# Routing moved into the attention stage of a fused attention and mixture-of-experts kernel, with the first group's maxima in two halves

**Profiler page.** One profiled execution on the slowest core, in us unless ns is written; L12 is line 12 of the kernel. 1 busy time (PEld: TensorE's weight loads), 2 busy tenths in 40 slices (PEclk: granted clock), 3 DMA queues, 4 the chain that ended last, 5 costly groups with the idle time before them and its releaser, 6 DMA issues.

```text
span 962.1 us, 15975 instructions
## 1 busy us (share of the span) xinstructions
PE 845.0 (88%) x4786; PEld 409.1 (43%) x4786; DVE 601.8 (63%) x1881; ACT 536.8 (56%) x1271; POOL 406.1 (42%) x494
## 2 busy tenths in 40 slices
PE   5998067898699999999999999999999898999876
PEld 4887011222244444444444444444444333343333
DVE  6774668777365656656566565566656577777324
ACT  6884000666355555555556556555555556666664
POOL 4543154875243434343332434343343234434453
PEclk9998555999899999999999999999999999999999
DMA  7999950041617162351716144171612436653353
GB/s 226 339 279 253 153 143 2 3 78 24 78 45 104 42 102 59 67 84 45 105 51 99 51 77 79 46 105 46 99 51 62 110 108 135 151 126 103 107 165 110
DMA packets 101251, 98.93 MB, mean 103 GB/s; under 512 B 39968, under 2 KB 80160, under 8 KB 101168
## 3 DMA queue, kind: packets, MB, share of 16 engines
q1 hardware_dynamic: 92176, 78.89, 38.5%
q0 software_dynamic: 8992, 19.03, 7.8%
HBM read 63.00 MB, written 34.48 MB: 101 GB/s over the span
## 4 chain that ended last, share of the span: by engine, by line
PE 61%; DMA 7%; ACT 6%; DVE 5%; issue 4%; SPq 2%; POOL 1%; DVEq 0%; POOLq 0%; ACTq 0%
PE ps_gu L1123 14%; PE ps_o L1106 13%; PE ps_s L1092 11%; PE ps_ring L1066 10%; PE ps_gu L1137 7%; DMA we<-heads_scratch 3%; ACT prob L923 3%; PE ps_ring L1076 2%; DVE masked_out L944 2%; PE ps_x L1116 2%; PE ps_x L1131 1%; PE ps_gu L1172 1%; DMA ids<-slots_scratch 1%; DVE neg_max L942 1%; DMA slots_scratch<-pairs,slot 1%
## 5 line engine op out<-in xcount | busy, mean ns | idle before, releaser
L923 ACT ACTIVATE prob<-ps_s 128x512 f32<-128x512 f32 (+3 forms) x768 | 361.3, 495 | 319.4 <-PE ps_s L1092 316.2
L944 DVE CUSTOM_DVE_ANT_0 masked_out<-ps_ring,mask_b 128x256 bf16<-128x256 f32 (+3 forms) x512 | 231.8, 488 | 133.9 <-PE ps_ring L1066 125.2
L1092 PE MATMUL ps_s<-q_stack,k_stack 99*128 99x512 bf16 (+3 forms) x768 | 249.8, 334 | 27.4 <-ACT prob L923 21.3
L1066 PE MATMUL ps_ring<-k_stack,q_stack 96*128 96x512 bf16 (+3 forms) x768 | 237.7, 344 | 31.2 <-PEq L396 18.8
L942 DVE TENSOR_REDUCE neg_max<-ps_ring 128x1 f32<-128x512 f32 x256 | 171.3, 688 | 82.0 <-PE ps_ring L1066 75.2
L1106 PE MATMUL ps_o<-prob,v_ext 128*32 128x512 f32 (+3 forms) x1536 | 165.6, 504 | 0.0
L1123 PE MATMUL ps_gu<-we,sx 128*128 x288 | 151.1, 606 | 2.9 <-ACT sx L869 2.9
L1092 PEld LDWEIGHTS ps_s<-q_stack,k_stack 99*128 99x128 bf16 x768 | 74.1, 97 | 175.6 <-ACT prob L923 122.9
L846 POOL TENSOR_SCALAR_AFFINE_SELECT prob<-prob 128x512 f32<-128x512 f32 x128 | 81.1, 639 | 136.5 <-ACT prob L923 135.9
L800 POOL DMA_INDIRECT y_scratch<-slot_out,ids x72 | 72.0, 1000 | 126.5 <-ACT slot_out L886 81.9
L1066 PEld LDWEIGHTS ps_ring<-k_stack,q_stack 96*128 96x128 bf16 x768 | 71.6, 99 | 123.4 <-DVE neg_max L942 36.3
(11 more groups left out here) (156 smaller groups left out, 990.6 us busy)
## 6 DMA issues: line engine op xcount, KB each, us to landing
parts_scratch<-part SPq DMA_DIRECT2D x32, 384.0 KB, 4.2
q_stack<-parts_scratch SPq DMA_DIRECT2D x96, 128.0 KB, 6.0
k_stack<-parts_scratch SPq DMA_DIRECT2D x96, 128.0 KB, 6.5
we<-y_scratch SPq DMA_DIRECT2D x32, 256.0 KB, 2.8
we<-in_x SPq DMA_DIRECT2D x8, 512.0 KB, 4.8
xn_scratch<-we SPq DMA_DIRECT2D x8, 512.0 KB, 5.8
we<-in_x SPq DMA_DIRECT2D x32, 128.0 KB, 2.2
out<-we SPq DMA_DIRECT2D x32, 128.0 KB, 1.7
```

Source lines behind the costliest of these rows:

```text
L923: nc.scalar.activation(prob[:, s % P_SETS, h, :w], ps_s[:, U % S_BANKS, :w], ACT.Exp, scale=SCALE).then_inc(exp_done, 1)
L944: last = nc.vector.tensor_tensor_reduce(masked_out[:, slot, w * r:w * (r + 1)], src[:, r], m["mask_b"][:, SW - w:], -1.0, -MASKED, ALU.add ...
L1066: last = nc.tensor.matmul(ps_ring[:, slot, w * r:w * (r + 1)], q_stack[:PR, n % STACKS, h + r, P * j:P * (j + 1)], k_stack[:PR, n % STACKS ...
L1092: nc.tensor.matmul(ps_s[:, U % S_BANKS, :w], k_stack[:SR, n % STACKS, h, P * i:P * (i + 1)], q_stack[:SR, n % STACKS, h, first:first + w], ...
```

**Timings so far.**

| | before |
|---|---|
| median of 3 runs, us | 970.57 (967.01 to 970.86) |
| profiled execution, us / its span, us | 963.83 / 962.1 |
| TensorE busy, share of the span | 88% |
| VectorE, ScalarE, GpSimd busy | 63%, 56%, 42% |
| reduction of one 128x512 maximum on VectorE (L942), mean | 688 ns |
| scores matmul (L1092), mean | 334 ns |
| one scatter on GpSimd (L785), mean | 972 ns, x64 |

**Reference program.**

```
for the attention half (xn is the layernorm of x):
q, k, v = split_heads(xn @ Wq + bq), split_heads(xn @ Wk + bk), split_heads(xn @ Wv + bv)   # 16 heads of 16
scores = where(causal, einsum('bhqd,bhkd->bhqk', q, k) * scale, -inf)
attn = softmax(scores); attention = (attn @ v).reshape(B, T, C) @ Wo + bo
for the expert half:
router_logits = xn @ Wr                                  # 8 experts
topk_logits, selected = top_k(router_logits, 2); router_probs = softmax(topk_logits)
for e in range(8):
    w_e = where(selected == e, router_probs, 0).sum(-1)
    out += (clip(silu(xn @ Wg[e]), -7, 7) * (xn @ Wu[e])) @ Wd[e] * w_e
result = x + attention + out                             # x: 4 x 1024 x 256
```

**Modification.**

`route_phase` is removed. The choice of the experts is done by VectorE at the start of the third block; the ranks by 33 small matmuls between the first maxima; the sums over tiles, the slots and the owners of the experts' tiles by GpSimd. SyncE's queued loads stand at the start of the third block. Of group 0, only the maxima of the first half of the queries (steps 1 to 4 of the plan) come before its scores; the others are put two to a slot beside the scores of its first four steps, and a second turn, split and row load follows before step 4. Group 1's maxima of the last three steps, which came before group 0's scores, now lie in its steps 3 to 5. Two scatters come before the first group in place of 24, the others are spread up to slot 102 (before up to 89); experts' tiles begin at 2.575 groups in place of 2.2, their numbers are loaded 3.2 tiles ahead in place of 1.8 and gathered 1.8 ahead in place of 1.1.

```
-EARLY_SCATTERS = 24
+EARLY_SCATTERS = 2
...
-    for s in [*range(MAX_FROM, NS), *range(MAX_FROM)]:
-        maxima("first", 0, s, range(HG))
-    put("first", "turn", 0)
-    for s in range(MAX_FROM, NS):
-        maxima("first", 1, s, range(HG))
+
+    early = [s for s in range(NS) if MAXES[s][0] < QT // 2]
+    for s in early:
+        maxima(("first", s), 0, s, range(HG))
+    put("turn first", "turn", 0, 0)
+    late = iter([(s, h) for s in [*range(MAX_FROM, NS), *range(MAX_FROM)] if s not in early for h in range(HG)])
     for n in range(GROUPS):
         for s in range(NS):
             group = n + 1 if s < MAX_FROM else n + 2
             for h in range(HG):
+                if n == 0:
+                    for unit in islice(late, 2):
+                        maxima((n, s, h), 0, unit[0], [unit[1]])
+                    if s in (4, 5):
+                        maxima((n, s, h), 1, MAX_FROM + s - 3, [h])
                 if group < GROUPS:
                     maxima((n, s, h), group, s, [h])
             if s == 3 and n:
                 put((n, s, "sums"), "rows", n - 1, 1)
+            if s == 3 and not n:
+                put((n, s, "sums"), "turn", n, 1)
+                maxima((n, s, "sums"), 1, MAX_FROM, range(HG))
             if s == 7:
                 put((n, s, "sums"), "rows", n, 0)
             if s == MAX_FROM - 1 and n + 1 < GROUPS:
-                put((n, s, "sums"), "turn", n + 1)
+                put((n, s, "sums"), "turn", n + 1, 2)
...
-FIRST_EXPERT = 2.2 * GROUP_COUNT
+FIRST_EXPERT = 2.575 * GROUP_COUNT
...
-SCATTER = {2 + 9 * i // 4: i + EARLY_SCATTERS for i in range(2 * TILES - EARLY_SCATTERS)}
-IDS_LOAD, GATHER, X_TURN, X_COPY = expert_slots(-1.8), expert_slots(-1.1), expert_slots(0), expert_slots(0.05)
+SCATTER = {3 + 8 * i // 5: i + EARLY_SCATTERS for i in range(2 * TILES - EARLY_SCATTERS)}
+IDS_LOAD, GATHER, X_TURN, X_COPY = expert_slots(-3.2), expert_slots(-1.8), expert_slots(0), expert_slots(0.05)
...
-            def max_rows(n):
-
-                sp.wait_ge(split_ready, n + 1)
+            def max_rows(n, time=2):
+                sp.wait_ge(split_ready, n + 1 + (time > 0))
                 for r in range(3):
                     sp.dma_start(q_stack[PR + r:PR + r + 1, n % STACKS].rearrange("o h (j t) -> o (h j) t", t=P),
-                                 max_part[:, r]).then_inc(max_loaded[n % 2], 16)
+                                 max_part[:, r]).then_inc(max_loaded[time if time < 2 else n % 2], 16)
...
-            max_rows(0)
+            for n in range(1, STACKS):
+                for part in range(len(Q_PARTS)):
+                    load_stack(sp, m, parts_dram, n, part)
+            for e in range(EXPERTS_EARLY, E):
+                load_expert(sp, a, e, w_moe[:, e], m["experts_loaded"])
+            for par in range(2):
+                sp.wait_ge(m["parts_stored"][par], 16 * 2 * KC * NSUP // 2)
+            max_rows(0, 0)
             for n in range(GROUPS):
                 for s in range(NS):
+                    if n == 0 and s == 4:
+                        sp.wait_ge(scores_done, HG * s)
+                        max_rows(0, 1)
...
+            tt, ts = nc.gpsimd.tensor_tensor, nc.gpsimd.tensor_scalar
+            per_expert = lambda v, n: v.rearrange("p (o e) -> p o e", o=1).broadcast_to([P, n, E])
+
+            def fold(to, src, by, op):
+
+                w = src.shape[2] // 2
+                while w > 1:
+                    link(tt(by[:, :, :w], src[:, :, :w], src[:, :, w:2 * w], op))
+                    src, w = by, w // 2
+                link(tt(to, src[:, :, 0], src[:, :, 1], op))
+
+            def route():
+                nc.gpsimd.iota(order, [[0, TILES], [-1, E]], base=E, channel_multiplier=0,
+                               allow_small_or_imprecise_dtypes=True).then_inc(order_ready, 1)
+                nc.gpsimd.memset(ones[:], 1.0).then_inc(route_built, 1)
+                nc.gpsimd.memset(chosen[:, TILES], 0.0).then_inc(route_built, 1)
+                pool.wait_ge(route_built, 2)
+                nc.gpsimd.affine_select(out=upper[:], in_=ones[:], compare_op=ALU.is_gt, fill=0.0, base=0,
+                                        pattern=[[1, P]], channel_multiplier=-1).then_inc(route_built, 1)
+                nc.gpsimd.iota(bound[:], [[P, TILES]], base=0, channel_multiplier=0,
+                               allow_small_or_imprecise_dtypes=True).then_inc(route_built, 1)
+                nc.gpsimd.iota(number[:], [[1, MOE_TILES]], base=0, channel_multiplier=0,
+                               allow_small_or_imprecise_dtypes=True).then_inc(route_built, 1)
+                link(nc.gpsimd.memset(start[:, 0], 0.0))
+                values(0)
+                pool.wait_ge(route_built, 5)
+                pool.wait_ge(placed, 1)
+
+                for e in range(E):
+                    last = ts(above[:, e], bound[:], place[:, TILES, e:e + 1], None, ALU.is_lt)
+                link(last)
+                fold(tiles_of[:], above, above, ALU.add)
+                link(nc.gpsimd.tensor_copy(start[:, 0, 1:], tiles_of[:, :E - 1]))
+                for n, shift in enumerate((1, 2, 4)):
+                    nc.gpsimd.tensor_copy(start[:, n + 1, :shift], start[:, n, :shift])
+                    link(tt(start[:, n + 1, shift:], start[:, n, shift:], start[:, n, :E - shift], ALU.add))
+                link(ts(tiles_of[:], start[:, 3], float(P), None, ALU.mult))
+                link(tt(t1, place[:, :TILES], per_expert(tiles_of[:], TILES), ALU.add))
+                for n, mark in enumerate((first_mark, second_mark)):
+                    link(tt(t0, t1, mark, ALU.mult))
+                    fold(total[:], t0, t0, ALU.add)
+                    link(nc.gpsimd.tensor_copy(m["slot"][:, n], total[:]))
+
+            def find_owners():
+
+                for e in range(E):
+                    last = ts(begun[:, :, e], number[:], start[:, 3, e:e + 1], None, ALU.is_ge)
+                link(last)
+                fold(number[:], begun[:], begun, ALU.add)
+                link(ts(number[:], number[:], -1.0, None, ALU.add))
+                nc.gpsimd.tensor_copy(m["owner"][:], number[:]).then_inc(owners_ready, 1)
+
+            route()
             for i in range(EARLY_SCATTERS):
                 scatter(i)
+            find_owners()
...
+            nc.vector.memset(neg_max[:, 0], 0.0)
+            choose()
+            for s in range(1, 5):
+                ring(("first", s))
+            ring("turn first")
             for n in range(GROUPS):
+                if n == 1:
+                    weights_of_choices()
...
-                    pe.wait_ge(max_loaded[n % 2], 48 * (n // 2 + 1))
+                    pe.wait_ge(max_loaded[n % 2], 48 * (n // 2 + 1 + n % 2))
+                if (n, s, h) == (0, 4, 0):
+                    pe.wait_ge(max_loaded[1], 48)
...
+            def ranks(i):
+
+                if i == 0:
+                    pe.wait_ge(route_built, 3)
+                    pe.wait_ge(chosen_ready, 1)
+                    nc.tensor.matmul(ps_place, upper[:], chosen[:], start=True, stop=False)
+                for t in range(HG * i, HG * (i + 1)):
+                    last = nc.tensor.matmul(ps_place[:, t + 1:], ones[:], chosen[:, t:t + 1].broadcast_to([P, TILES - t, E]),
+                                            start=False, stop=t == TILES - 1)
+                last.then_inc(ranked, 1)
+
+            for s in range(1, 5):
+                if s > 1:
+                    for i in range(3 * s - 6, min(3 * s - 3, TILES // HG)):
+                        ranks(i)
+                ring(("first", s))
+            ring("turn first")
...
-        route_phase(nc, m, a, parts_dram)
```

More of the change, by code:

```diff
@@ L1 @@
 from contextlib import ExitStack
-from itertools import count
+from itertools import count, islice
 import numpy as np
@@ L391, in load_stack @@
         sp.dma_start(stk[D * part:D * (part + 1), n % STACKS], view[which, parts[part], n]).then_inc(m["stack_loaded"][n % STACKS], 16)
[L394 to L510, removed]
@@ L640, in core_phase @@
         ps = lambda name, shape: stack.enter_context(nc.psum_tensor(name, shape, F32))
-        prob, heads_out = sb("prob", [P, P_SETS, HG, SW]), sb("heads_out", [P, 2, SW])
         neg_max, max_part = sb("neg_max", [P, 2, HG, QT]), sb("max_part", [HG * QT, 3, P], BF16)
         neg_late, max_rest = sb("neg_late", [P, 2, HG, QT // 2]), sb("max_rest", [HG * QT, P])
-        recip, masked_out = sb("recip", [P, 2, 4, HG]), sb("masked_out", [P, 2, SW], BF16)
+        masked_out = sb("masked_out", [P, 2, SW], BF16)
+        x_in, y_out = sb("slot_in", [P, MOE_RING, C]), sb("slot_out", [P, MOE_RING, C])
+        chosen, upper, ones = sb("chosen", [P, TILES + 1, E], BF16), sb("upper", [P, P], BF16), sb("ones", [P, P], BF16)
+        place, bound = sb("place", [P, TILES + 1, E]), sb("bound", [P, TILES])
+        number, begun = sb("number", [P, MOE_TILES]), sb("begun", [P, MOE_TILES, E])
```

(79 more changed lines are left out.)

**Predicted.** Up to the first scores a series of steps, not an engine, was taken to bound the kernel; then TensorE is nearly full. -30.5 - 8 + 29 + 4 = -5.5 us gave 965 us, 949 to 979 in 8 of 10 cases.

**Outcome.** Run time went up by 1.4%.

The change makes the kernel slower: 984.42 us (median of 4 runs, 981.59 to 988.16) against 970.72 us (967.01 to 973.89), a ratio of 1.0137 with an interval of 1.0101 to 1.0172.

A forecast was written before the change was run, and what follows sets the result against it.

The forecast's parts named there:

- four terms: Whole kernel: start -30.5 us, tiles' numbers fetched further ahead -8, group 0 +29, group 1 +4; sum -5.5 us.
- The first scores start at about 134 us, 30.5 us earlier: Start of group 0: row loads issue behind SyncE's queued loads, at 125.93 + 0.67 us, and land 7.16 us later.
- Group 0 grows by some 29 us: Group 0: moved maxima bound its first four steps on VectorE; second turn, split and rows cost about 10 us, 3 filled.
- the sentence on the other side: Groups 0 and 1: late rows, half clock and GpSimd's backlog make losses exceed gains by 7 us, 978 us; slower 0.29.
- Group 1 becomes GpSimd's and grows by about 4: Group 1: GpSimd, with 30 scatters a group at 0.97 + 0.30 us, bounds it and adds about 4 us.
- Numbers fetched further ahead save about 8 us: First gathered experts' tiles: ends a 5.35 us wait and a smaller one behind it, with half-clock time about 8 us.

**Why the prediction was wrong.**

The prediction was 965 us, a sum of four terms that came to -5.5 us; measured were 984.42 us, +13.7, outside its range and on the other side. The main cause of the slowdown is the split of group 0's maxima into two halves, with the second beside the first four steps of scores. With this part alone undone, and all else of the change kept, the kernel took 956.73 us (0.9834 of the kernel before); with this part alone put into the kernel before, it took 993.0 us against the 973.16 of the kernel before measured beside it. It costs 20 us in the kernel before and 28 in the kernel after, and the intervals of the two overlap; the rest of the change gains 13. Step by step, in the traces, the prediction had group 0 too short by 10.7 us and all from group 2 on too short by 11.2 (3.2 lost in place of 8 won); these two steps failed.

- **"The first scores start at about 134 us, 30.5 us earlier": right mechanism, a little too large.** They started at 137.6, 27.0 us earlier. As the prediction said, the rows were ready (116.3 us) and stood behind SyncE's queued loads until 126.77; the last of the three loads was issued at 128.06, which the sum left out, and landed 9.45 us later instead of the 7.16 taken from the kernel before. Whether the bulk loads ahead of it made it slower isn't shown: the DMA engines were 86% busy in these 9.45 us and 3% in the 7.16, but with the halves alone put into the kernel before, the same load took 8.87 us at 4%. With the rows issued ahead of the weights the scores started at 125.6 us and the kernel took 970.38 us.
- **"Group 0 grows by some 29 us": the first step that failed, by its size.** It grew by 39.7 us (34.1 to 73.8), and 10.7 us more than said would alone turn the forecast of -5.5 into a loss. Its own terms, 19 us of group 0's maxima, 8 of group 1's, and a second trip of 10 with 3 of these inside, add up to 34; why 29 was put down isn't said. Measured were three terms. From the first score to the sixteenth it was 28.8 us in place of 8.9: 19.9 more, about the 19 that was said; in a slot of 2.04 us VectorE worked for all but 0.18. From the sixteenth score until the second rows had landed it was 11.8 us in place of 0.9: 10.8 more, about the 10. The remaining eight steps took 33.3 us in place of 24.3: 9.0 more, where 5 was left for group 1's maxima; with these steps at full clock from their start they took 30.0 us.
- **What was not in the sum: the time that the split wastes ahead of the scores.** From 116.3 to 137.6 us TensorE, VectorE and ScalarE did nothing, with maxima left to compute, as these stand in TensorE's program behind scores that wait. The kernel with the halves undone fills this time (VectorE busy 24.9 of 27.4 us) and starts its scores at 143.7, only 6.1 us later. So the right question was not how much earlier the scores start than before, but how much earlier than with all maxima first: 6 us, for 34 us more in group 0 (73.8 against 39.9).
- **Half clock, named only in the sentence on the other side.** TensorE's granted clock was 0.50, its lower level of 1.2 GHz, from 116 to about 196 us; in the kernel before it was full by 170. Keeping TensorE busy with unread matmuls brought 3.3 us in the last eight steps (1.9 of them lost again as the matmuls outlasted the wait) and 2.0 in the first four slots, and then the clock fell again beside VectorE's work. It is a part of the 39.7 us, some 5 of them where it could be shown, not their cause. What the twelve slots after would take at full clock was never seen; VectorE is busy for 16.6 of their 19.8 us, so by an estimate from that a full clock would have saved 3 us at most.
- **"Group 1 becomes GpSimd's and grows by about 4": a small term, too large here.** Group 1 grew by 1.8 us. With the halves undone GpSimd's price came out: TensorE waited 5.8 us for its masks, about half of the 11.9 us by which groups 0 and 1 together were longer than before. In the kernel after TensorE had no such wait in group 0, which is long enough for GpSimd to keep up.
- **"Numbers fetched further ahead save about 8 us": the second step that failed, in this kernel.** Group 2 was 8.7 us shorter, but the experts' tiles begin 0.375 groups later, and a group with tiles takes 55.6 us where one without takes 36.0: 0.375 x 19.6 = 7.4 us of the 8.7 is work put off, and it came back, with more: from group 3 on the kernel after needs 11.9 us more, 3.2 us lost in all where 8 were to be won. (From group 3 to the end the six kernels with the later place took 676.0 to 682.5 us, the two with the old one 669.3 and 674.8, so some of the 11.9 may be chance.) Of the old wait (5.4 and 2.1 us for the first two gathered tiles) 1.2 us were left on its place, but the last of the scatters now landed at 270.2 us in place of 236.8, GpSimd's masks came late (4.7 us of waits from 205 to 300 us) and the clock fell to 0.74 from 260 to 280. With the later place alone in the kernel before, and its 24 scatters made early as before, the wait was gone, group 2 took 43.1 us in place of 58.1 and the kernel 961.32 us against 969.97: there the 8 us of the forecast are met by the times, though its trace, of the longest of its four executions, shows only 3.8. What the later scatters took of it in the kernel after fits the 49.4 us of its group 2, and wasn't tried alone.
- **What moving the routing is worth by itself stays open.** With the halves undone the change gains 13.2 us, and the later place of the experts' tiles alone gains 8.7 in the kernel before; the ratios 0.9834 (0.9765 to 0.9904) and 0.9889 (0.9821 to 0.9958) aren't told apart. In the traces the first scores come 20.9 us earlier than before, groups 0 and 1 give 11.9 of it back, and group 2 takes 50.3 us where with the later place alone it takes 43.1.

Together: -27.0 + 39.7 + 1.8 - 8.7 + 11.9 = 17.7 us between the two spans. What in the last 11.9 us is the work put off and what the closer packing of the output stage (the end from group 15's first scores on took 58.6 us at a clock of 0.87, against 53.2 at 1.00) wasn't separated; all six kernels with the later tiles show an end of 56.4 to 60.3 us, the two with the old place 53.2 and 55.1.

**What to carry to other kernels.**

Starting a consumer earlier by giving it half of its input is worth only what the engines would otherwise idle: compare it with doing all of the input first, on the same timeline, and look at what each engine does while the first half travels. In programs with a fixed order per engine, work put "beside" a waiting instruction waits with it, and the split pays the trip (11 us here) a second time. A short transfer that the critical path waits for belongs ahead of bulk loads in the issuing engine's program, and when a stage's start is moved later, the work that it held is to be added where it ends up before the gain is counted.

**What the hardware showed that was not expected.**

- A TensorE that the profile calls busy can stay at half clock for long. From 137.6 to 168.0 us, in the kernel after, it was busy for 26.8 of 30.4 us at 0.50, with fills waiting 0.2 to 0.4 us for VectorE in each slot; in the kernel before, with scores and maxima close behind each other from 164.6 us on, the clock was full from about 168. Unread matmuls ran at 218 ns each (65 in 14.19 us) at full clock, and starts lay 0.43 us apart at half. The Trainium skill, TensorE: Matmul & The Clock Gate, Part 1: The HAM clock gate, gives 215.7 and 426.7 ns for 512 columns at its two levels, and the trace agrees.
- Rows of 8 KB, written from 32 partitions into one, took 5.3 to 9.5 us from the last issue to landing where group 0's scores waited for them (5.33 us with the rows loaded ahead of the weights, 9.45 in the kernel after); the last scatter landed 8.0 us after its issue on GpSimd in the kernel before and 10.2 after in the changed one. No engine's busy time shows such trips.
